# Attention and mixture of experts on eight cores: a score stack for each batch, one-hot maxima, rotary copies on the engines

## The chip, the cores and the metric

One Trainium2 chip, eight cores that run the same program on different data: each has 4 of the 32 batches of 256 tokens. The metric is the device time in microseconds of the slowest core; three runs of the kernel before had a median of 143.78 us. TensorE is called PE below, VectorE DVE, ScalarE ACT, GpSimd POOL; SyncE's queue is SP. PEld is TensorE's weight load.

## What is computed

A layer with attention and a routed feed-forward part, each followed by a residual sum and a norm (D 128, 16 heads of 8, 32 rotary dimensions shared by all heads, 8 experts and a shared one of width 256, the two best experts of each token):

```python
c_kv = x @ W_kv_down
k_rope = rotary(c_kv @ W_k_rope); q_rope = rotary(x @ W_q_rope)
scores = einsum('bqhd,bkhd->bhqk', q, k) + einsum('bqr,bkr->bqk', q_rope, k_rope)[:, None]
w = softmax(where(causal, -inf, scores / scale))
x = layernorm(x + (einsum('bhqk,bkhd->bqhd', w, v) @ W_o))
h = gelu(einsum('td,edf->tef', xt, Wu)); y = einsum('tef,efd->ted', h, Wd)
moe = einsum('ted,te->td', y, top2_weights(softmax(xt @ Wg)))
x = layernorm(x + gelu(xt @ W1) @ W2 + moe)
```

## The kernel before

Every f32 product is made of three f16 products: an operand is split into a rounded part (hi) and the rest (lo), and PE adds hi x hi, hi x lo and lo x hi. So nearly every matmul operand passes through a rounding on ACT and a subtraction on DVE or POOL.

**Scores.** For each batch a *stack* in SBUF holds, for each of 16 heads, the query and key columns: 96 rows of the rotary part (the same for all heads), 24 rows of the head's own part in its three hi/lo products, and 2 rows for the maxima. `round_rope` and `split_rope` make the rotary rows. `spread_rope` (line 469) copies them to some heads on ACT or DVE; for batches 1 to 3 it fills four heads, and `spread_rows` (line 505) copies these to the other twelve by one DMA of 1152 KB. `stack_heads` (lines 491, 495) moves the head rows by DMAs of 64 KB. There are three stacks for four batches (`ST_BUFS`), so batch 3 waits (`stack_free`) for the last score matmul of batch 0.

**Two passes over the scores.** `max_group` (lines 647, 651) makes masked scores of two or four heads with the queries on the partitions, and `reduce_max` (line 1020) on DVE takes their negative maxima, 12 groups per batch. `transpose_max` turns the maxima, ACT and DVE split them into hi and lo (`copy_max`, `split_max`), and `stack_max` (line 558) puts them into the stack's last two rows by two DMAs; the keys' rows there hold ones. `score_group` (line 674) then computes the scores again with the keys on the partitions and the maxima subtracted by those rows. `exp_group` (line 841, ACT) takes exponentials, `mask_group` (line 932, POOL) masks the diagonal blocks, `values_step` (line 693) multiplies with the values, which stand with a column of ones in `v_pad`. Batch 0 has its maxima in two pieces of 8 heads, the others in one:

```python
                if not later:

                    pe.wait_ge(st_max[FIRST_PIECE[n] + piece], MAX_STACKED)
                    if n == 0:
                        pe.wait_ge(ld_ones, 16)
```

**Behind the scores.** `copy_av`, `transpose_av`, `normalise`, `transpose_attn`, `copy_attnT`, `project_out`, `residual`, the first norm (`moments1`, `variance1`, `deviation1`, `norm1`), `transpose_x1`, `router`. Then for each of 9 experts `up`, two gelus on ACT (lines 887 and 888, f16 and f32), `split_hidden` (line 434) on DVE or POOL, `down`, and `add_expert` (line 1112) on DVE. The weights `wide` arrive in six thirds (`load_wide`), are rounded and scaled by ACT (lines 810, 812) and split on POOL or DVE (`wide_lo`, line 407).

**Order.** Five tables of words `step:batch:part@bank` are run through in their order, one per engine; `@bank` is one of seven PSUM banks, and PE waits until the bank's last reader is done. An engine never passes a waiting step, and neither do the DMA queues of SP and ACT. Names that come in the prediction: `rotate` (line 1014) multiplies with cosine and sine, `add_rope` adds the products, `place_values` writes `v_pad`, `split_qk` and `split_ckv` make low parts, `wide_hi` rounds the wide weights.

## Time and profile before

| what | value |
|---|---|
| median of three runs | 143.78 us (143.26 to 145.75) |
| the profiled execution | 144.24 us |
| its span, first to last instruction, slowest core | 142.4 us |
| spans of the eight cores | 138.7 to 142.4 us |
| PE, DVE, ACT, POOL busy | 86%, 70%, 72%, 59% of the span |
| mean granted TensorE clock of the slowest core | 0.936 |

The profile is of the slowest core. Its times start at the first instruction; what the execution's time has beyond the span lies around it. A busy share is a mean over stages with different bounds: the windows below tell them apart. The granted clock is 1.00 at 2.4 GHz and 0.50 at 1.2 GHz.

### The profile page before, as it was taken

To read this page: it belongs to the slowest core of one execution; us is meant where nothing else is said; L and a number is where in the kernel's file an instruction comes from. 1 tells how busy PE (TensorE), PEld (TensorE's weight loads), DVE (VectorE), ACT (ScalarE), POOL (GpSimd) and SP (SyncE) were. 2 spreads that over 40 slices of the span, in tenths; PEclk is the share of its full clock that TensorE was granted. 3 is DMA by queue.
4 is the path that set the end of the run, shared out by engine and by line. 5 is a ranking of instruction groups with operands and counts; after the bars stand their busy time and mean duration, and the time that the engine had idled before them with its cause. 6 is when DMAs were issued, how large, how long until landed. Compare 5 with 4: busy or idle time off the path is not lost.

```text
span 142.4 us, 3937 instructions; the slowest of 8 cores (138.7 to 142.4 us)
## 1 busy us (share of the span) xinstructions
PE 122.2 (86%) x1480; PEld 92.9 (65%) x1480; DVE 99.8 (70%) x274; ACT 102.8 (72%) x205; POOL 83.7 (59%) x150
## 2 busy tenths in 40 slices
PE   6575987847993899999999999999999999999920
PEld 4344753624651647766876677889999889999910
DVE  0479889971987058969962452499578999898850
ACT  3375969472463667795999999789988968958702
POOL 7360220920131483796769975659999865987632
PEclk9999999595599569999999999999999999999998
DMA  4634568999965039930000000000000100100011
GB/s 118 188 100 104 103 133 123 220 239 186 192 179 172 13 82 208 190 81 0 5 5 5 0 0 7 0 0 7 0 0 5 36 5 0 37 5 0 5 39 37
DMA packets 7684, 10.07 MB, mean 71 GB/s; under 512 B 690, under 2 KB 5906, under 8 KB 7666
## 3 DMA queue, kind: packets, MB, share of 16 engines
q1 hardware_dynamic: 6090, 6.94, 23.0%
q10 hardware_dynamic: 1576, 2.88, 8.7%
q8 instruction: 12, 0.20, 0.6%
q14 instruction: 6, 0.05, 0.1%
HBM read 4.12 MB, written 0.52 MB: 33 GB/s over the span
## 4 chain that ended last, share of the span: by engine, by line
PE 62%; DMA 12%; DVE 11%; issue 5%; ACT 4%; POOL 2%; SPq 2%; ACTq 1%; POOLq 0%; DVEq 0%
PE banks L580 28%; PE avbank L693 9%; PE banks L674 9%; DMA stacks<-stacks 7%; PE banks L651 6%; PE banks L647 5%; DVE tokens L1112 5%; DMA wa_in<-w_attn 3%; DMA stacks<-qk 2%; PE banks L702 1%; ACT stacks L469 1%; SPq L495 1%; DVE hid_lo L434 1%; DVE wa_lo L984 1%; ACTq L495 1%
## 5 line engine op out<-in xcount | busy, mean ns | idle before, releaser
L841 ACT ACTIVATE probs<-banks 128x512 f32<-128x512 f32 x48 | 25.4, 601 | 14.5 <-PE banks L674 14.5
L1020 DVE TENSOR_REDUCE neg_max<-banks 128x2 f32<-128x512 f32 (+1 forms) x48 | 30.2, 681 | 7.1 <-PE banks L651 7.0
L932 POOL TENSOR_SCALAR_AFFINE_SELECT probs<-probs 128x256 f32<-128x256 f32 (+1 forms) x48 | 23.0, 497 | 20.2 <-ACT probs L841 18.8
L434 POOL TENSOR_TENSOR hid_lo<-wide_in,hid_hi 128x512 f16<-128x512 f32 x24 | 27.8, 1181 | 5.8 <-ACT wide_in L888 5.8
L580 PE MATMUL banks<-wide_hi,hid_hi 128*128 128x128 f16 x144 | 25.1, 219 | 0.1
L580 PE MATMUL banks<-wide_lo,hid_hi 128*128 128x128 f16 x144 | 25.1, 219 | 0.0
L580 PE MATMUL banks<-wide_hi,hid_lo 128*128 128x128 f16 x144 | 25.1, 219 | 0.0
L887 ACT ACTIVATE hid_hi<-banks 128x512 f16<-128x512 f32 x36 | 22.2, 616 | 3.3 <-PE banks L580 3.1
L1112 DVE SCALAR_TENSOR_TENSOR tokens<-banks,gates,tokens 128x128 f32<-128x128 f32 x64 | 19.4, 344 | 7.3 <-PE banks L580 5.7
L888 ACT ACTIVATE wide_in<-banks 128x512 f32<-128x512 f32 x36 | 22.4, 623 | 0.0
L647 PE MATMUL banks<-causal,ident_bf 128*128 128x256 bf16 (+1 forms) x48 | 17.0, 354 | 4.2 <-DMA stacks<-stacks 2.0
L651 PE MATMUL banks<-stacks 120*128 120x256 f16 (+1 forms) x128 | 20.3, 269 | 0.0
L580 PE MATMUL banks<-x1T_hi,wide_hi 128*128 128x256 f16 x72 | 19.7, 273 | 0.0
L580 PE MATMUL banks<-x1T_hi,wide_lo 128*128 128x256 f16 x72 | 19.6, 273 | 0.0
L580 PE MATMUL banks<-x1T_lo,wide_hi 128*128 128x256 f16 x72 | 19.6, 273 | 0.0
L674 PE MATMUL banks<-stacks 122*128 122x128 f16 (+1 forms) x128 | 15.4, 265 | 3.9 <-issue 3.9
L693 PE MATMUL avbank<-probs,v_pad 128*32 128x256 f32 (+1 forms) x256 | 15.4, 342 | 0.1
L651 PEld LDWEIGHTS banks<-stacks 120*128 120x128 f16 x128 | 12.6, 109 | 3.9 <-issue 1.4
L674 PEld LDWEIGHTS banks<-stacks 122*128 122x128 f16 x128 | 10.5, 104 | 7.2 <-issue 5.0
L580 PEld LDWEIGHTS banks<-wide_hi,hid_hi 128*128 128x128 f16 x144 | 14.1, 98 | 0.8 <-issue 0.5
L580 PEld LDWEIGHTS banks<-wide_lo,hid_hi 128*128 128x128 f16 x144 | 14.1, 98 | 0.2
L580 PEld LDWEIGHTS banks<-wide_hi,hid_lo 128*128 128x128 f16 x144 | 14.1, 98 | 0.0
(135 smaller groups left out, 242.1 us busy)
## 6 DMA issues: line engine op xcount, KB each, us to landing
stacks<-stacks SPq DMA_DIRECT2D x3, 1152.0 KB, 10.1
wide_in<-w_up ACTq DMA_DIRECT2D x3, 384.0 KB, 4.6
wide_in<-w_down ACTq DMA_DIRECT2D x3, 384.0 KB, 7.6
stacks<-qk SPq DMA_DIRECT2D x17, 64.0 KB
xT_in<-x_turned SPq DMA_DIRECT2D x4, 128.0 KB, 4.9
tokens<-x SPq DMA_DIRECT2D x1, 512.0 KB, 13.8
stacks<-qk ACTq DMA_DIRECT2D x7, 64.0 KB
out<-tokens SPq DMA_DIRECT2D x3, 128.0 KB, 1.8
```

The costliest lines, as they stand in the source:

```text
L434: engine.tensor_tensor(hid[LO][:, e, :], hid_full[:, e, :], hid[HI][:, e, :], ALU.subtract).then_inc(semaphores["split_hidden"], 1)
L580: mm = pe.matmul(to, stationary[a], moving[b], start=start and j == 0, stop=stop and j == 2)
L647: pe.matmul(scores[:, :, t * P:keys], ident_bf[:, :], causal[:, :].unsqueeze(1).to_broadcast([P, nh, P]), start=True, stop=False, skip_gro ...
L651: mm = pe.matmul(scores[:, a, :], q[:, h0 + a, t * P:keys], k[:, h0 + a, 0:keys], start=False, stop=(a == nh - 1), skip_group_check=True)
L674: mm = pe.matmul(bank[:, a * width:(a + 1) * width], k[:, h, kt * P:(kt + 1) * P], q[:, h, kt * P:T], start=True, stop=True)
L693: mm = pe.matmul(avbank[32 * j:32 * j + 32, part, cols], v_pad[:, n % V_BUFS, kt, h, :], p_cols, start=(s == 0), stop=(s == N_AV - 1), ski ...
L841: act.activation(probs[:, g, :], bank_of["score_group", n, g], ACT.Exp, scale=SCORE_SCALE).then_inc(act_exp, 1)
L887: act.activation(hid[HI][:, e, :], of, ACT.Gelu, scale=UNSCALE)
L888: act.activation(hid_full[:, e, :], of, ACT.Gelu, scale=UNSCALE).then_inc(act_gelu, 1)
L932: pool.affine_select(out=block_of, in_=block_of, compare_op=ALU.is_ge, fill=0.0, base=0, pattern=[[0, heads], [1, P]], channel_multiplier= ...
L1020: dve.tensor_reduce(maxima(n)[:, t, piece, first:first + nh], bank_of["max_group", n, g].rearrange("p (h k) -> p h k", h=nh), AX_X, ALU.ma ...
L1112: dve.scalar_tensor_tensor(tokens[:, n, t, :], of[:, t * D:(t + 1) * D], gates[:, n, t, e - 1:e], tokens[:, n, t, :], ALU.mult, ALU.add).t ...
```

## The change

There is a stack, a set of rotary rows and of `qk` for every batch, and `stack_free` and its waits are gone. The rounded head parts are written once by ACT as a pair and copied to their old places by a new step `repeat_qk` (DVE for batch 0, POOL for the others), so that each head DMA moves whole rows of 512 elements. For batch 0 the maxima's DMAs go: each score matmul is followed by a second one into the same columns, whose stationary side is a one-hot column of `selector`, repeated over 128 columns, and whose moving side is `max_rows`, with hi in rows 0 and up and lo in rows 32 and up. The rotary rows of batch 0 are copied by engines in quarters, of batch 1 in halves, and only batches 2 and 3 are spread by the big DMA. Max groups run by quarters of the heads. Scaling the wide weights is a step of its own (`wide_scale`, ACT or POOL), as is `copy_xT`. Four of the loads of wide weights stay on ACT's queue, two go to SP's. `tokens` takes the place of `xT_in` and is laid out in pairs of neighbouring tokens. The values have three buffers. All five orders are new.

```diff
+LO_ROWS = 32
...
-Q_HI, K_LO, Q_LO, K_HI = range(4)
+Q_HI, K_LO, Q_LO, K_HI, HI_PAIR = range(5)
-ST_BUFS, V_BUFS = 3, 2
...
-MAX_GROUPS = [(t, h, 4 >> t) for half in range(2) for t in range(NT)
-              for h in range(half * NH // 2, (half + 1) * NH // 2, 4 >> t)]
+MAX_GROUPS = [(t, h, 4 >> t) for quarter in range(4) for t in range(NT)
+              for h in range(quarter * NH // 4, (quarter + 1) * NH // 4, 4 >> t)]
...
+V_BUFS = 3
+MAX_DIRECT = [0]
...
-SHARED_STEPS = ["wide_lo", "split_x", "add_rope", "split_rope", "split_hidden"]
+SHARED_STEPS = ["repeat_qk", "wide_lo", "split_x", "add_rope", "split_rope", "split_hidden"]
-SPREAD_DMA = [1, 2, 3]
-SPREAD_HEADS = [[(0, NH // 4)] if n in SPREAD_DMA else [(0, NH // 2), (NH // 2, NH)] for n in range(NB)]
+SPREAD_DMA = [2, 3]
+SPREAD_PARTS = [4, 2, 2, 2]
+SPREAD_HEADS = [[(0, NH // 4)] if n in SPREAD_DMA else
+                [(i * NH // parts, (i + 1) * NH // parts) for i in range(parts)] for n, parts in enumerate(SPREAD_PARTS)]
...
 PE_ORDER = """
-    down_project:2:0@4 keep_warm:0:1 project_rope:1:0@3 down_project:3:0@0 project_qk:1:0@6 project_v:1:0@1
+    down_project:2:0@4 down_project:3:0@3 project_qk:1:0@0 project_rope:1:0@6 project_rope:2:0@1
...
-        blank = sb("blank", [P, 512], BF16)
+        blank = sb("blank", [P, P], BF16)
+        blanks = blank[:, :].unsqueeze(1).to_broadcast([P, NT, P])
...
-        qk = sb("qk", [P, 2, 4, T], F16)
+        qk = sb("qk", [P, NB, 6, T], F16)
-        rope_rows = sb("rope_rows", [ROPE_ROWS, 2, 2, T], F16)
-        stacks = sb("stacks", [P, ST_BUFS, NH, 2, T], F16)
+        rope_rows = sb("rope_rows", [ROPE_ROWS, NB, 2, T], F16)
+        stacks = sb("stacks", [P, NB, NH, 2, T], F16)
-        max_rows = parts("max_rows", [NH, sum(MAX_PIECES), T])
+        max_rows = sb("max_rows", [LO_ROWS + NH, sum(MAX_PIECES), T], F16)
+        selector = sb("selector", [LO_ROWS + NH, NH], F16)
...
-        tokens = sb("tokens", [P, NB, NT, D])
+        tokens = xT_in[:, :, :].rearrange("p b (t d) -> p b t d", t=NT)
...
-        x_tiles = x.rearrange("b (t p) d -> p b t d", p=P)
-        out_tiles = out.rearrange("b (t p) d -> b p t d", p=P)
+        x_tiles = x.rearrange("b (p t) d -> p b t d", p=P)
+        out_tiles = out.rearrange("b (p t) d -> b p t d", p=P)
...
+            def repeat_qk(n, j):
+                engine.wait_ge(act_qk_hi, n + 1)
+                engine.tensor_copy(qk[:, n, Q_HI:K_HI + 1:K_HI - Q_HI, :], qk[:, n, HI_PAIR:HI_PAIR + 2, :]
+                                   ).then_inc(semaphores["repeat_qk"], 1)
...
+        def input_steps(engine, engine_copy, times, scaled, turned):
+            def wide_scale(n, j):
+                which, third = divmod(j, NX // THIRD)
+                e = slice(third * THIRD, (third + 1) * THIRD)
+                engine.wait_ge(ld_wide[j], 16)
+                times(wide_in[:, which, e, :], wide_in[:, which, e, :], W_SCALE).then_inc(scaled, 1)
+            def copy_xT(n, j):
+                engine.wait_ge(ld_x[n], 16)
+                engine_copy(xT[HI][:, n, :], xT_in[:, n, :]).then_inc(turned, 1)
...
             def spread_rope(n, part):
-                stack_free(engine, n)
-                row = rope_rows[:, n % 2].rearrange("p s t -> p (s t)")
+                row = rope_rows[:, n].rearrange("p s t -> p (s t)")
                 engine_copy(
-                    stacks[0:ROPE_ROWS, n % ST_BUFS, first:end].rearrange("p h s t -> p h (s t)"),
+                    stacks[0:ROPE_ROWS, n, first:end].rearrange("p h s t -> p h (s t)"),
                     row.unsqueeze(1).to_broadcast([ROPE_ROWS, end - first, 2 * T])).then_inc(done, 1)
...
-        def stack_free(engine, n):
-
-            wait(engine, pe_score, (n - ST_BUFS + 1) * N_GROUPS)
...
             def load_tokens(n, j):
+                for b in range(NB):
+                    sp.wait_ge(*made["split_x", b, 0])
                 sp.dma_start(tokens[:, :, :, :], x_tiles).then_inc(ld_tokens, 16)
...
             def stack_max(n, j):
-                stack_free(sp, n)
                 at, heads = FIRST_PIECE[n] + j, NH // MAX_PIECES[n]
-                for part, done in [(HI, act_max), (LO, dve_max_lo)]:
+                for part, first, done in [(HI, 0, act_max), (LO, LO_ROWS, dve_max_lo)]:
                     sp.wait_ge(done, at + 1)
                     row = MAX_ROWS + part
-                    sp.dma_start(stacks[row:row + 1, n % ST_BUFS, j * heads:(j + 1) * heads, 0, :],
-                                 max_rows[part][0:heads, at, :]).then_inc(st_max[at], 16)
+                    sp.dma_start(stacks[row:row + 1, n, j * heads:(j + 1) * heads, 0, :],
+                                 max_rows[first:first + heads, at, :]).then_inc(st_max[at], 16)
 
...
-                if len(SPREAD_HEADS[n]) == 2:
-                    if g % HALF == 0:
-                        pe.wait_ge(*made["spread_rope", n, g // HALF])
-                elif g == 0:
-                    pe.wait_ge(*made["spread_rope", n, 0])
-                elif MAX_GROUPS[g][1] >= SPREAD_HEADS[n][-1][1]:
+                t, h0, nh = MAX_GROUPS[g]
+                starts = [first for first, _ in SPREAD_HEADS[n]]
+                if t == 0 and h0 in starts:
+                    pe.wait_ge(*made["spread_rope", n, starts.index(h0)])
+                elif n in SPREAD_DMA and t == 0 and h0 == SPREAD_HEADS[n][-1][1]:
                     pe.wait_ge(st_spread[n], SPREAD_STACKED)
-                t, h0, nh = MAX_GROUPS[g]
...
             def score_group(n, g, bank):
                 piece, later = divmod(g, N_GROUPS // MAX_PIECES[n])
-                if not later:
-                    pe.wait_ge(st_max[FIRST_PIECE[n] + piece], MAX_STACKED)
-                    if n == 0:
-                        pe.wait_ge(ld_ones, 16)
                 kt, first, heads = SCORE_GROUPS[g]
                 width = T - kt * P
-                q, k = (stacks[0:STACK_ROWS, n % ST_BUFS, :, side, :] for side in range(2))
+                if n in MAX_DIRECT:
+                    if not later:
+                        pe.wait_ge(dve_max_lo, FIRST_PIECE[n] + piece + 1)
+                    if g == 0:
+                        pe.wait_ge(pool_consts, 9)
+                    rows = MAX_ROWS
+                else:
+                    if not later:
+                        pe.wait_ge(st_max[FIRST_PIECE[n] + piece], MAX_STACKED)
+                    if g == 0:
+                        pe.wait_ge(ld_ones, 16)
+                    rows = STACK_ROWS
+                q, k = (stacks[0:rows, n, :, side, :] for side in range(2))
+                at = FIRST_PIECE[n] + piece
+                in_piece = NH // MAX_PIECES[n]
                 for a, h in enumerate(range(first, first + heads)):
-                    mm = pe.matmul(bank[:, a * width:(a + 1) * width], k[:, h, kt * P:(kt + 1) * P], q[:, h, kt * P:T],
-                                   start=True, stop=True)
+                    to = bank[:, a * width:(a + 1) * width]
+                    mm = pe.matmul(to, k[:, h, kt * P:(kt + 1) * P], q[:, h, kt * P:T],
+                                   start=True, stop=n not in MAX_DIRECT)
+                    if n in MAX_DIRECT:
+                        chosen = selector[0:LO_ROWS + in_piece, h % in_piece:h % in_piece + 1]
+                        mm = pe.matmul(to, chosen.to_broadcast([LO_ROWS + in_piece, P]),
+                                       max_rows[0:LO_ROWS + in_piece, at, kt * P:T], start=False, stop=True)
                 mm.then_inc(pe_score, 1)
...
-                    mm = three(bank[:, t * P:(t + 1) * P], [part[:, t * P:(t + 1) * P] for part in attnT], wo)
+                    mm = three(bank[:, t * P:(t + 1) * P], [part[:, t::NT] for part in attnT], wo)
...
             def wide_hi(n, j):
                 which, third = divmod(j, NX // THIRD)
-                act.wait_ge(ld_wide[j], 16)
                 e = slice(third * THIRD, (third + 1) * THIRD)
-                act.mul(wide[HI][:, which, e, :], wide_in[:, which, e, :], W_SCALE).then_inc(act_wide_hi, 1)
-                act.mul(wide_in[:, which, e, :], wide_in[:, which, e, :], W_SCALE).then_inc(act_wide_hi, 1)
+                act.wait_ge(*made["wide_scale", 0, j])
+                act.copy(wide[HI][:, which, e, :], wide_in[:, which, e, :]).then_inc(act_wide_hi, 1)
...
+            pool.memset(max_rows[:, :, :], 0.0).then_inc(pool_consts, 1)
+            pool.memset(selector[:, :], 0.0).then_inc(pool_consts, 1)
+            pool.wait_ge(pool_consts, 7)
+            for part, row in enumerate([0, LO_ROWS]):
+                pool.affine_select(out=selector[:, :], in_=selector[:, :], compare_op=ALU.not_equal, fill=1.0, base=-row,
+                                   pattern=[[-1, NH]], channel_multiplier=1).then_inc(pool_consts, 1)
+                pool.wait_ge(pool_consts, 8 + part)
...
             def clear_values(n, j):
-                pool.memset(v_pad[:, :, :, :, :], 0.0).then_inc(pool_pads, 1)
-                pool.wait_ge(pool_pads, 4)
+                pool.memset(v_pad[:, n], 0.0).then_inc(pool_pads, 1)
+                pool.wait_ge(pool_pads, 3 + 2 * n + 1)
                 for quad, heads in enumerate(QUADS):
                     at_col = 9 * quad + SUMCOL if quad < 3 else SUMCOL
                     step = heads[1] - heads[0]
-                    for buf in range(V_BUFS):
-                        ones = pool.memset(v_pad[:, buf, :, heads[0]:heads[3] + 1:step, at_col:at_col + 1], 1.0)
+                    ones = pool.memset(v_pad[:, n, :, heads[0]:heads[3] + 1:step, at_col:at_col + 1], 1.0)
                 ones.then_inc(pool_pads, 1)
```

SP's queue, from the last head rows of batch 1 to the last maxima (`stacks<-stacks` is the DMA of `spread_rows`, `max_rows` that of `stack_max`). Before:

```order
L491 DMA stacks<-qk 8x16x256
L505 DMA stacks<-stacks 96x3x2048
L558 DMA stacks<-max_rows_hi 1x8x256
L558 DMA stacks<-max_rows_lo 1x8x256
L550 DMA tokens<-x 128x8x128
L505 DMA stacks<-stacks 96x3x2048
```

and now:

```order
L590 DMA xT_in<-x 128x4x256
L534 DMA stacks<-qk 8x8x512 x2
L583 DMA stacks<-ones_rows 2x64x256
L534 DMA stacks<-qk 8x8x512
L512 DMA wide_in<-w_up 128x768 x2
L544 DMA stacks<-stacks 96x3x2048
L534 DMA stacks<-qk 8x8x512 x2
L597 DMA stacks<-max_rows 1x16x256 x2
L544 DMA stacks<-stacks 96x3x2048
```

The spreading DMA of batch 1 and the four DMAs of batch 0's maxima are gone; the first of the two spreading DMAs left is batch 2's, behind two loads of weights, and batch 3's stands behind the two DMAs of batch 1's maxima.

DVE, from the last quarter of batch 0's reductions into batch 1's (`neg_max` is `reduce_max`, `stacks<-rope_rows` is `spread_rope`). Before:

```order
L1020 TENSOR_REDUCE neg_max<-banks 128x2 x4
L1014 TENSOR_TENSOR rope_products<-banks,rope 128x512
L984 SCALAR_TENSOR_TENSOR qk<-banks,qk 128x256 x2
L1020 TENSOR_REDUCE neg_max<-banks 128x4
L984 SCALAR_TENSOR_TENSOR max_rows_lo<-banks,max_rows_hi 8x256
```

and now:

```order
L441 TENSOR_TENSOR rope_rows<-rope_sum,rope_rows 32x256
L443 TENSOR_TENSOR rope_rows<-rope_sum,rope_rows 32x256
L1066 TENSOR_REDUCE neg_max<-banks 128x4
L500 COPY stacks<-rope_rows 96x2048
L500 COPY stacks<-rope_rows 96x4096
L1030 SCALAR_TENSOR_TENSOR qk<-banks,qk 128x256 x2
L1066 TENSOR_REDUCE neg_max<-banks 128x2 x2
```

The copies of the first four heads of batch 2 and of the last eight of batch 1 have come between the reductions of batch 0.

ACT, from the last exponentials of batch 0 to the first of batch 1 (`probs<-banks` is `exp_group`). Before:

```order
L841 ACTIVATE probs<-banks 128x512 x6
L810 ACTIVATE wide_hi<-wide_in 128x768
L812 ACTIVATE wide_in<-wide_in 128x768
L841 ACTIVATE probs<-banks 128x512
L848 COPY av_sb<-avbank 128x512
```

and now:

```order
L879 ACTIVATE probs<-banks 128x512 x3
L500 COPY stacks<-rope_rows 96x2048
L936 ACTIVATE v_pad<-banks 128x4x3x8 x2
L936 ACTIVATE v_pad<-banks 128x2x4x8
L886 COPY av_sb<-avbank 128x512
L856 CAST wide_hi<-wide_in 128x768 x2
L879 ACTIVATE probs<-banks 128x512 x3
```

The copy of batch 3's first four heads and the values of batch 3 now stand between the two batches' exponentials on ACT, and the copy of batch 0's average ahead of batch 1's first exponential.

## Rows read from the trace of the kernel before

**Rows 1.** Windows: start:end, us, busy us of PE, PEld, DVE, ACT, POOL; clock, DMA.
```profile
17.60:48.00 30.40, 22.25 (x184) 13.12 (x185) 22.38 (x41) 17.15 (x30) 7.59 (x10) 0.79 0.84 172
48.00:83.30 35.30, 35.30 (x438) 23.62 (x435) 23.84 (x68) 29.77 (x61) 26.76 (x52) 0.94 0.28 58
83.30:136.00 52.70, 52.34 (x718) 47.78 (x714) 41.17 (x135) 44.42 (x98) 40.30 (x58) 1.00 0.03 10
```

**Rows 2.** Chain of waits, 19.87 to 57.38 us: start, us, engine and line.
```profile
19.87 1.91 ACT stacks L469
21.80 10.08 DMA stacks<-stacks
32.01 0.58 PE banks L647
...
36.38 0.21 PE banks L647
36.60 0.43 PE banks L651 x2
...
43.95 2.85 issue
...
57.26 0.11 PE banks L647
57.38 0.22 PE banks L651 x2
```

**Rows 3.** Windows, columns as above, of three stretches between events.
```profile
9.30:18.92 9.62, 7.32 (x106) 5.57 (x107) 8.49 (x20) 6.93 (x12) 1.74 (x3) 1.00 0.53 133
...
18.92:43.08 24.16, 18.86 (x156) 10.96 (x153) 19.20 (x36) 14.53 (x23) 7.29 (x10) 0.79 0.93 178
54.41:85.33 30.92, 30.92 (x413) 21.77 (x414) 21.52 (x70) 27.73 (x57) 23.44 (x49) 1.00 0.25 52
```

**Rows 4.** Timeline of DVE: start, us, line, operation.
```profile
9.70 1.39 DVE L451 CAST rope_rows<-rope_sum 64x256 f16<-64x256 f32 x3
...
18.92 4.26 DVE L1020 TENSOR_REDUCE neg_max<-banks 128x4 f32<-128x512 f32 x7
...
41.79 1.29 DVE L1020 TENSOR_REDUCE neg_max<-banks 128x2 f32<-128x512 f32 x2 [0.31 <-PE banks L651]
```

**Rows 5.** Timeline of ACT: start, us, line, operation.
```profile
47.42 3.04 ACT L841 ACTIVATE probs<-banks 128x512 f32<-128x512 f32 x6 [3.33 <-PE banks L674]
...
85.33 0.60 ACT L887 ACTIVATE hid_hi<-banks 128x512 f16<-128x512 f32 x1
```

**Rows 6.** Groups by line and form: busy us, mean ns; idle before.
```profile
L469 DVE COPY stacks<-rope_rows 96x2048 f16<-96x2048 f16 x1 | 0.7, 690 | 4.1 <-PE banks L674 4.1
L469 DVE COPY stacks<-rope_rows 96x4096 f16<-96x4096 f16 x1 | 1.2, 1212 | 0.0
L412 DVE TENSOR_TENSOR xT_lo<-xT_in,xT_hi 128x256 f16<-128x256 f32 x1 | 0.4, 425 | 0.0
L1014 DVE TENSOR_TENSOR rope_products<-banks,rope 128x512 f32<-128x512 f32 x4 | 2.8, 688 | 1.8 <-PE banks L615 1.8
L932 POOL TENSOR_SCALAR_AFFINE_SELECT probs<-probs 128x512 f32<-128x512 f32 x16 | 9.8, 637 | 0.7
L407 POOL TENSOR_TENSOR wide_lo<-wide_in,wide_hi 128x768 f16<-128x768 f32 x5 | 8.2, 1643 | 7.5 <-ACT wide_in L812 7.4
L810 ACT ACTIVATE wide_hi<-wide_in 128x768 f16<-128x768 f32 x6 | 5.0, 838 | 0.0
L848 ACT COPY av_sb<-avbank 128x512 f32<-128x512 f32 x4 | 2.3, 586 | 1.1 <-PE avbank L693 1.1
```

**Rows 7.** Line 505, the row copies' DMAs, from issue to landing.
```profile
DMA to landing us min/median/max: 9.0/10.1/14.9
```

**Rows 8.** Line 434 on DVE: durations; then its group by form.
```profile
L434 DVE TENSOR_TENSOR hid_lo<-wide_in,hid_hi x12: 658/692/1695, 86.4 to 131.8; 128x512 f16<-128x512 f32 x12
...
L434 DVE TENSOR_TENSOR hid_lo<-wide_in,hid_hi 128x512 f16<-128x512 f32 x12 | 11.8, 995 | 0.7 <-ACT wide_in L888 0.7
```

More of the change, by code:

```diff
@@ L142 @@
[L142 to L145 removed]
+    copy_ckv:1:0 stack_heads:0:0 copy_ckv:2:0 round_rope:0:0 copy_ckv:3:0 place_values:0:0 copy_hi_qk:1:0
@@ L146 @@
+    copy_hi_x1:3:0 gelu:2:1 gelu:2:2 gelu:2:3 gelu:2:4 gelu:2:5 gelu:2:6 gelu:2:7 gap_tanh:2:0 gap_tanh:3:0
+    gelu:2:8 gelu:3:0 gelu:3:1 gelu:3:2 gelu:3:3 gelu:3:4 gelu:3:5 gelu:3:6 gelu:3:7 gelu:3:8 norm2:1:0
+    norm2:2:0 norm2:3:0 norm2:3:1
 """
 DVE_ORDER = """
[L148 to L150 removed]
@@ L499, in spread_rows @@
+                for group, slot in groups:
+                    engine.dma_start(to[rows[group]].rearrange("p h s t -> p h (s t)"),
+                                     of[:, slot:slot + 2, :].rearrange("p s t -> p (s t)")
+                                     ).then_inc(st_heads[n][half], 16)
             def spread_rows(n, j):
```

279 lines of the change are left out of this document (140 added, 139 removed).

## Prediction

> **What bounds the kernel now.** I read the windows of long stretches first [rows 1]. TensorE (PE) is busy for 35.30 of 35.30 us from 48.0 to 83.3 and for 52.34 of 52.70 us from 83.3 to 136.0, so behind 48 us the program is a queue of PE work. Between 17.6 and 48.0 it is busy for only 22.25 of 30.40 us, at a granted clock of 0.79, and no other engine is full either (DVE 22.38, ACT 17.15, POOL 7.59). The time to be had lies there. The chain of waits says what holds that stretch up [rows 2]: ACT's copy of the first four heads' rotary rows of batch 1 (1.91 us), then 10.08 us of DMA that copies them to the other twelve heads, then at 32.01 the max group of batch 1 that needed them. At 43.95 PE waits 2.85 us more, for the two DMAs that bring the maxima of batch 0's second half. Both waits leave PE at the lower of its two levels: two matmuls of a max group take 0.43 us at 36.60 and 0.22 us at 57.38, the mask in front of them 0.21 against 0.11, so a group of two heads costs 0.64 us at 1.2 GHz and 0.33 at 2.4. The third thing is DVE: its 24 maximum reductions of batches 0 and 1 and what stands between them keep it busy for 19.20 us between the first reduction at 18.92 and the last of batch 1, which ends at 43.08 (41.79 + 1.29) [rows 3, 4]. From batch 1's first exponential (54.41) to the first gelu (85.33) ACT is busy for 27.73 of 30.92 us [rows 3, 5]; that stage is ACT's, with 3.2 us of waits in it.
>
> **The change, stage by stage.** I follow the same four points through the new orders, with durations of this profile.
>
> *To the first reduction.* Before it DVE loses add_rope, three rounding casts, place_values:1, rotate:2, split_rope:1 and one copy of eight heads; it gains three copies of four heads, three split_x, split_qk:2, split_ckv:3 and repeat_qk:0. Four heads cost 0.69 us on DVE and eight 1.21, a subtraction of 256 columns 0.42, a rotation 0.69 [rows 6], the casts 1.39 [rows 4]. Removed: 0.42 + 1.39 + 0.6 (place_values, three small operations, under 0.42 each) + 0.69 + 0.84 + 1.21 = 5.1. Added: 3 x 0.69 + 3 x 0.42 + 0.84 + 0.42 + 0.4 = 5.0. The 0.4 is repeat_qk, 512 f16 columns, which no row shows; the copy of 2048 f16 columns at 0.69 bounds it above, zero below. The work is the same; of the 1.1 us that DVE idles there (8.49 busy of 9.62 [rows 3]) most can go, or none where the head rows come late. I take 18.0 for 18.92. The repeats on POOL (0.64 to 1.64 us each, by the mask of 512 columns and the subtraction of 768 [rows 6]) feed only the head rows of batches 1 to 3, which are needed some ten microseconds later.
>
> *To the end of batch 1's reductions.* Batch 1 no longer waits for a DMA of rows. The DVE work between the two ends is the 19.20 shown, plus a rotation (0.69), split_rope (0.84), a copy of four heads (0.69) and one of eight (1.21), less split_ckv (0.42) and split_qk (0.84): 21.4 us. DVE becomes the bound of the stage, which ends at 39.4 instead of 43.08. The one-hot matmuls are 32, as many as batch 0's score matmuls: 16 of 256 columns and 16 of 128. At 0.11 us for 256 columns (half of the 0.22 for two [rows 2]) and half that for 128 they add 2.6 us of PE, 5.3 at the low level. They are hidden as long as DVE paces the stage: a group of two heads takes PE 0.33 and DVE 0.60 (seven reductions in 4.26 [rows 4]). What they replace, batch 0's four small DMAs, was worth between nothing (the first piece's was covered by the wait for copied rows, behind which PE's scores stood) and the 2.85 us shown with the low level after it.
>
> *To the first exponential of batch 1.* DVE needs three reductions, split_max and split_rope:3 (1.8 + 0.42 + 0.84) to 42.5. Then ACT copies the first four heads of batch 3 (1.9, as at 19.87 [rows 2]) to 44.4, places values (0.6), copies the average (0.59) and rounds two of the six parts of the wide weights (2 x 0.84 [rows 6]) to 47.3. POOL scales these weights now; no row shows that, so 0.64 to 1.64 us by the same two rows of POOL, and ACT may wait up to 0.9 of it. I take 47.4 against 54.41: 7.0 earlier.
>
> *To the first gelu.* Of the 27.73 us of ACT work shown, one pair of rounding and scaling (1.68) and one copy of the average (0.59) leave the stretch: 25.5, so 72.9 without waits. One wait is the crux. Batch 3's four heads are ready at 44.4, and SP then issues the 1152 KB for its other twelve. Such a copy took 9.0, 10.1 and 14.9 us [rows 7]; all three ran beside other loads. Now the wide weights are in by then, and 1152 KB at the 172 GB/s of the early stretch [rows 1] are 6.9 us, an estimate and the lower end. PE needs the rows at max_group:3:3, which it reaches at 51 to 52 (DVE: 42.5, eleven reductions, normalise, split_max and one more). Queued behind that group on PE are eight more, two values steps and the transpose for which copy_attnT:0 waits; behind copy_attnT on ACT stand all exponentials of batch 2. ACT comes to it at 55.6 (twelve exponentials at 0.51, six in 3.04 [rows 5], a copy, a pair of 1.68). From the landing to the transpose PE needs about 4 us at the high level (six groups of 0.33, three of 0.44, values) and 7.6 at the low. So ACT waits nothing at a landing of 51.4, 1.9 to 5.5 us at 53.5 (9.0) and 3.0 to 6.6 at 54.6 (10.1). I take 1.9, the shortest row at the high level: first gelu at 74.8 against 85.33, 10.5 us earlier.
>
> *Behind it.* The last 57.07 us (142.4 less 85.33) are PE's stage and the tail, and the same matmuls remain; the new order there I cost at nothing, within -1 and +5.5 (below). Stores and the token load by pairs of rows are off the path: the tokens are issued near 20 us and wanted by the first residual, behind 55.
>
> Sum: 74.8 + 57.1 = 131.9 us of span, and 1.84 around it (144.24 against 142.4), is 133.7 beside the profiled 144.24. The median shown, 143.78, lies 0.46 under that, so I forecast **133.2 us**. A difference of 2% either way is about what a measurement of this kernel can tell from no change.
>
> **The rivals.** *Batch 3's copy decides.* The 1.9 us become 6.6 at a landing after 10.1 us with PE at its low level, and 11.4 at the 14.9 row: 137.9 and 142.7. For it speaks that SP issues the copy behind stack_max:1 and that ACT makes the four heads late; against it, that fewer loads run by then.
>
> *DVE binds the last stage.* It takes 17 split_hidden of 36 now, before 12. Their row shows 0.66 us at least, 0.69 in the middle and 1.70 at most [rows 8]. If all 17 took 1.70, DVE's 41.17 busy us of that stage [rows 1], less 11.8 for the twelve, plus 28.9, are 58.2, above the 52.7 of the stage: 5.5 later, 138.7. The Trainium skill ("SBUF — State Buffer", section "SBUF: two separate sides") says that a DVE operation with two SBUF inputs and a GpSimd operation that reads SBUF share a port pair under an exclusive lock, and that the later one blocks until the other ends; the spread from 0.69 to 1.70 agrees with it. Against this rival: POOL loses five subtractions of its own, and the twelve had a mean of 0.995.
>
> *Slower: PE stays at 1.2 GHz through the early stage.* Place: 18 to 47 us. PE has about 22 us of work there at the high level (33 max groups 12.1, batch 0's scores with one-hot 5.3, about 4.6 of values, projections and transposes). DVE's pace leaves it idle for a third of the time, and the same stretch stood at a granted clock of 0.79 before. At 1.2 GHz throughout, the 22 become 44 in 29 us: 15 us later, 148. With half of the work there it is 33, 4 us later: 137. It makes the kernel slower by 2% from nine tenths of that work at the low level. Against it: between its waits PE came back to the high level each time (0.22 for two at 57.38 [rows 2]).
>
> *The front's gain doesn't arrive*, because what feeds the last stage runs PE dry: batch 1's x1 is transposed only behind six down projections of batch 0. Price: up to batch 1's nine ups, 54 matmuls at 0.11, 5.9 us: 139.
>
> **How the numbers follow.** Forecast, 131 to 136: 0.57. Below 131 (no wait in ACT's stage, 131.3, and a little of the last stage): 0.10. Batch 3's copy: 0.16, a quarter of it above 140.9. DVE in the last stage: 0.06. PE dry: 0.05. PE slow: 0.06, two thirds of it past 2%. Within 2% (140.9 to 146.7) are 0.04 of the copy's and 0.04 of the last three, past it 0.04, so faster has 0.88. The range of 129.5 to 139.5 holds the forecast, the case under it and most of the copy's.
>
> **What would show it.** The first gelu stands at 73 to 77 us of the span and batch 1's first exponential at 46 to 49; the reductions of batches 0 and 1 run in a row and end by 41; no DMA of rows stands in the chain of waits before 45 us; PE is as full in the last stage as now. I am wrong if the granted clock in 18 to 48 us is below 0.79, if PE waits for stacks<-stacks at batch 3 for over 4 us, or if the stretch from the first gelu to the end is longer than 59 us.

## The result and the profile after

The changed kernel takes **150.19 us** (median of 4 runs, 148.72 to 150.71) where the kernel before took 143.52 in the same series (142.78 to 145.75): a ratio of 1.045, 95% interval 1.0353 to 1.0548. The forecast was 133.2 and faster; the kernel is 4.5% slower. Ratios, here and below, leave out executions in which one die was disturbed or the time was over 1.5% above the kernel's fastest, while medians take all. The profiled execution has a span of 147.9 us on its slowest core, core 1.

The windows of after, cut at the points of the forecast (columns as in [rows 1]):

```profile
24.00:32.00 8.00, 7.01 (x48) 3.20 (x47) 7.81 (x14) 6.04 (x12) 3.60 (x5) 1.00 1.12 152
32.00:40.00 8.00, 7.12 (x53) 4.23 (x51) 5.62 (x11) 1.32 (x3) 0.00 (x0) 0.83 1.06 184
40.00:48.00 8.00, 4.82 (x36) 2.06 (x34) 2.49 (x5) 2.69 (x4) 4.88 (x4) 0.71 0.86 206
48.00:56.00 8.00, 8.00 (x41) 3.65 (x40) 4.02 (x8) 3.50 (x7) 4.84 (x7) 0.60 0.23 70
56.00:64.00 8.00, 8.00 (x72) 4.92 (x72) 4.88 (x8) 4.41 (x8) 5.47 (x4) 0.79 0.36 96
64.00:90.65 26.65, 26.65 (x372) 18.97 (x370) 17.55 (x53) 25.58 (x52) 22.95 (x46) 1.00 0.06 19
90.65:147.90 57.25, 50.14 (x692) 46.90 (x689) 42.77 (x145) 43.72 (x98) 35.69 (x57) 0.96 0.04 11
```

The last stage, from the first gelu at 90.65, is 57.25 us long; before it was 57.07. So all but 0.2 us of the loss lies ahead of it, where the first gelu is 5.3 us later than before [rows 5], and in that part one stretch stands out: from 32 to 40 us POOL does nothing and ACT 1.32 us; from 40 to 48 PE is busy for 4.82 of 8; from 48 to 56 PE is full again but at a granted clock of 0.60, most of it at the low level, where two matmuls of a max group take 0.43 us instead of 0.22 (compare [rows 2]).

The chain of waits of after says what POOL and ACT stood for (start, us, what):

```profile
24.52 4.27 SPq L534
28.84 14.20 DMA wide_in<-w_up
43.12 2.15 POOL wide_in L1021
45.27 0.61 POOL probs L976
45.92 0.66 PE avbank L744 x8
46.58 0.33 PE banks L684
46.90 0.43 PE banks L688 x2
47.33 0.59 PE avbank L744 x8
47.92 0.33 PE banks L721
48.24 0.32 PE banks L725
```

In [rows 2] the chain held a copy of rotary rows here; that one is gone. In its place stands the load of the wide weights, issued by SP at 28.84, behind eighteen DMAs of head rows, of which the last took 4.27 us to issue; it landed 14.20 us later. Behind it are POOL's scaling, POOL's mask, and PE at the low level: a causal matmul, a score (L721) and a one-hot matmul (L725) at 0.32 to 0.33 each. POOL's and then ACT's own rows (start, us; in brackets the idle time before and its releaser):

```profile
29.04 2.92 POOL L976 TENSOR_SCALAR_AFFINE_SELECT probs<-probs 128x256 f32<-128x256 f32 x4
43.12 2.15 POOL L1021 TENSOR_SCALAR wide_in<-wide_in 128x768 f32<-128x768 f32 x1 [11.15 <-DMA wide_in<-w_up]
45.23 1.22 POOL L976 TENSOR_SCALAR_AFFINE_SELECT probs<-probs 128x512 f32<-128x512 f32 x2
```
```profile
33.00 3.88 ACTq L512 DMA_DIRECT2D wide_in<-w_down  x3
36.93 1.08 ACT L879 ACTIVATE probs<-banks 128x512 f32<-128x512 f32 x2 [5.24 <-PE banks L725]
45.31 0.83 ACT L856 CAST wide_hi<-wide_in 128x768 f16<-128x768 f32 x1 [7.06 <-POOL wide_in L1021]
65.02 1.57 ACT L879 ACTIVATE probs<-banks 128x512 f32<-128x512 f32 x3
```

Four masks of batch 0 are done at 31.96; the fifth stands 11.15 us behind a scaling that has nothing to do with it. ACT stands 7.06 us at `wide_hi`, with batch 0's seventh exponential behind it. Batch 1's first exponential comes at 65.02, before at 54.41 [rows 5]; the forecast was 47.4.

### The profile page after: what moved, and what is told of

The parts are those of the page before. It is cut to its first block, busy times and chain, and to the rows that moved or that the text cites. A ratio compares the mean times of both kernels' runs of the same rounds, so it can differ in the third digit from the quotient of the medians.

```text
span 147.9 us, 4001 instructions; the slowest of 8 cores (143.5 to 147.9 us)
## 1 busy us (share of the span) xinstructions
PE 131.2 (89%) x1512; PEld 97.3 (66%) x1512; DVE 101.6 (69%) x273; ACT 102.4 (69%) x213; POOL 89.8 (61%) x160
## 4 chain that ended last, share of the span: by engine, by line
PE 49%; ACT 12%; DMA 12%; DVE 10%; SPq 7%; issue 5%; POOL 3%; ACTq 1%; POOLq 0%; DVEq 0%
PE banks L619 23%; DMA wide_in<-w_up 10%; PE banks L721 6%; SPq L534 6%; PE avbank L744 6%; DVE xT_in L1158 5%; PE banks L688 5%; PE banks L684 4%; ACT hid_hi L925 3%; ACT wide_in L926 3%; ACT probs L879 3%; DMA wa_in<-w_attn 2%; PE banks L725 2%; POOL wide_in L1021 1%; DVE stacks L500 1%
## 5 line engine op out<-in xcount | busy, mean ns | idle before, releaser
L448 POOL TENSOR_TENSOR hid_lo<-wide_in,hid_hi 128x512 f16<-128x512 f32 x19 | 22.3, 1191 | 11.8 <-ACT wide_in L926 11.8
L976 POOL TENSOR_SCALAR_AFFINE_SELECT probs<-probs 128x256 f32<-128x256 f32 (+1 forms) x48 | 24.0, 527 | 6.0 <-ACT probs L879 5.7
L925 ACT ACTIVATE hid_hi<-banks 128x512 f16<-128x512 f32 x36 | 24.2, 671 | 4.3 <-PE banks L619 4.2
L926 ACT ACTIVATE wide_in<-banks 128x512 f32<-128x512 f32 x36 | 24.5, 680 | 0.0
L1158 DVE SCALAR_TENSOR_TENSOR xT_in<-banks,gates,xT_in 128x128 f32<-128x128 f32 x64 | 19.4, 345 | 5.1 <-PE banks L619 2.3
L688 PE MATMUL banks<-stacks 120*128 120x128 f16 (+1 forms) x128 | 20.9, 277 | 0.0
L721 PE MATMUL banks<-stacks 122*128 122x256 f16 (+3 forms) x128 | 18.5, 252 | 0.2 <-DVE neg_max L1066 0.2
L448 DVE TENSOR_TENSOR hid_lo<-wide_in,hid_hi 128x512 f16<-128x512 f32 x17 | 12.8, 767 | 4.0 <-ACT wide_in L926 3.9
L721 PEld LDWEIGHTS banks<-stacks 122*128 122x128 f16 (+1 forms) x128 | 10.5, 98 | 5.7 <-issue 1.9
## 6 DMA issues: line engine op xcount, KB each, us to landing
stacks<-stacks SPq DMA_DIRECT2D x2, 1152.0 KB, 14.3
```

What stands on the lines that cost most here:

```text
L448: engine.tensor_tensor(hid[LO][:, e, :], hid_full[:, e, :], hid[HI][:, e, :], ALU.subtract).then_inc(semaphores["split_hidden"], 1)
L688: mm = pe.matmul(scores[:, a, :], q[:, h0 + a, t * P:keys], k[:, h0 + a, 0:keys], start=False, stop=(a == nh - 1), skip_group_check=True)
L721: mm = pe.matmul(to, k[:, h, kt * P:(kt + 1) * P], q[:, h, kt * P:T], start=True, stop=n not in MAX_DIRECT)
L925: act.activation(hid[HI][:, e, :], of, ACT.Gelu, scale=UNSCALE)
L926: act.activation(hid_full[:, e, :], of, ACT.Gelu, scale=UNSCALE).then_inc(act_gelu, 1)
L976: pool.affine_select(out=block_of, in_=block_of, compare_op=ALU.is_ge, fill=0.0, base=0, pattern=[[0, heads], [1, P]], channel_multiplier= ...
```

## Experiments

A ratio is to the kernel before in the same series. From series to series the kernel before took 143.5 to 145.3, so ratios are what is compared. Times of single cores are spans. Experiments go by their numbers: the tenth kernel is that of (10).

**1. Early loads.** The first load goes to ACT's queue at about 8 us, the next two at about 12.5:

```diff
 ACT_ORDER
-  copy_xT:2:0 copy_hi_qk:0:0 ... place_values:0:0 ... round_rope:2:0 load_wide:0:2
+  copy_xT:2:0 load_wide:0:0 copy_hi_qk:0:0 ... place_values:0:0 load_wide:0:1 load_wide:0:2 ... round_rope:2:0
 SP_ORDER
-  stack_heads:2:0 load_wide:0:0 load_wide:0:1 spread_rows:2:0
+  stack_heads:2:0 spread_rows:2:0
```


> Theory A (the wide weights come in late, and GpSimd and ScalarE stand in order behind them): with the first three loads issued from ScalarE's queue at about 8 to 14 us, GpSimd's idle of 11.15 us ahead of the first scaling goes, batch 1's first exponential moves from 65.0 to 48 to 53 us, and the time falls from 150 to 134 to 140 us, below the kernel before (143.5). Rival B (the one-hot matmuls of batch 0 and the low clock they run at hold TensorE): the idle goes, but batch 1's first exponential stays later than 58 us and the time above 145. Rival C (transfers are the bound of this stage, whichever comes first): the wide weights land early, the heads and the copy of batch 2 land later by as much, TensorE waits for them instead, and the time stays within 146 to 151.

145.49 us, ratio 0.994 (0.988 to 0.999): level with the kernel before, and by the ratios 5% gained on the changed one. The standing is gone, but the forecast isn't reached; batch 1's first exponential came at 54.1 to 61.3 us over the cores, between what theory A and rival B say. The cores differ by 7 us, and the windows say why, first of core 0 (span 137.1), then of core 1 (span 144.2):

```profile
16.00:24.00 8.00, 7.27 (x71) 5.26 (x71) 7.04 (x14) 5.98 (x12) 2.50 (x4) 1.00 0.64 142
24.00:64.00 40.00, 39.03 (x365) 23.63 (x369) 34.90 (x61) 27.92 (x53) 28.76 (x35) 1.00 0.59 123
```
```profile
16.00:24.00 8.00, 5.11 (x56) 4.01 (x54) 7.35 (x14) 5.74 (x13) 3.40 (x4) 1.00 0.66 118
24.00:64.00 40.00, 38.44 (x289) 21.58 (x290) 28.97 (x52) 22.29 (x41) 22.11 (x24) 0.83 0.69 129
```

On core 1 PE was drier from 16 to 24 us (5.11 busy; it waited 1.58 us for batch 0's head rows), then got a clock of 0.83, and did 289 matmuls in the 40 us in which core 0 did 365. Even on core 0 PE is busy for 39.03 of 40 us: with the weights early PE itself bounds this stage, which my forecast had given to DVE. The narrower stretch of batch 0's and 1's reductions says the same, from 18 to 41 us on core 0:

```profile
18.00:41.00 23.00, 21.66 (x181) 12.52 (x185) 20.30 (x36) 15.72 (x30) 10.34 (x13) 1.00 0.86 157
```

**2, 3. Late use.** Scaling, rounding and splitting of the first three parts moved behind batch 0's masks and exponentials, with the loads of after (2) and with early loads (3):

```diff
 POOL_ORDER
-  mask_group:0:3 wide_scale:0:0 mask_group:0:4 ... wide_lo:0:0 ... wide_lo:0:1 ... wide_lo:0:2 ... mask_group:0:11
+  mask_group:0:3 mask_group:0:4 ... mask_group:0:11 wide_scale:0:0 wide_lo:0:0 wide_lo:0:1 wide_lo:0:2
```


> The loads stay where the change put them; only the scaling and rounding of the first three parts moves behind batch 0's masks and exponentials on GpSimd and ScalarE. Theory A: batch 0 no longer stands behind the weights; batch 1's first exponential comes at 52 to 57 us (the moved work of some 4 us on ScalarE now stands ahead of it) and the time is 137 to 143. Rival B: no more than 2 us off 150. Rival C: since no transfer is moved, the time falls as by theory A, to 137 to 143; only the first experiment tells C from A.

> Early loads and late use together. Theory A: the two remove the same wait, so this is within 2 us of the better of the two alone, 134 to 140. Rival B: above 145. Rival C: as the second experiment, no better than it.

157.66 (1.088, 1.079 to 1.098) and 156.16. All three theories missed the second kernel; of the third, rival B's "above 145" and rival C's "as the second" came true, but for a reason of my edit that neither names. The chain of the second kernel:

```profile
30.61 21.13 DMA stacks<-stacks
62.33 3.23 POOL wide_lo L420 x2
65.56 4.21 POOL wide_in L1020 x2
```

I had heaped over 12 us of POOL's work on the weights in front of batch 1's masks, and batch 2's copied rows came late besides. This doesn't speak against the standing; it says that the work has to be strewn between the masks, as the change strews it.

**4. Without one-hot matmuls.** `MAX_DIRECT = []`, and `stack_max:0:0`, `stack_max:0:1` back on SP's queue.

> The changed kernel with batch 0's maxima written to the stacks again (two transfers of 8 KB for each half, on SyncE's queue) and no one-hot matmuls. Theory A: SyncE's queue gets a wait for batch 0's maxima ahead of the heads and of the wide weights, which come no earlier: 149 to 154, not faster. Rival B: TensorE loses 24 moving matmuls at the low clock, the time falls to 146 or less.

155.98, ratio 1.076 (1.069 to 1.084). Rows of its chain:

```profile
25.04 3.62 SPq L597
28.71 11.73 DMA stacks<-max_rows
49.75 5.25 DMA stacks<-max_rows
```

Transfers of 8 KB took 11.73 and 5.25 us on a queue full of head rows, and PE waited 19.5 us for the two. What the one-hot matmuls replace would be dear in this kernel. The edit has a side effect: SP waits for these maxima and issued the two loads of weights 1.3 us later (30.10 for 28.84 on the profiled cores), so not all of the loss need be the maxima's.

**5 to 8. Loads behind the heads; keeping PE busy; later loads on SP.** (5) puts `load_wide:0:0` behind `place_values:0:0` and `load_wide:0:1` behind `spread_rope:0:3` on ACT; (6) adds four matmuls on a blank tile to the eight at `keep_warm:0:1` and three at each of three places between batch 0's max groups; (7) moves `load_wide:0:3` to `0:5` from ACT to SP behind `stack_heads:3:1`; (8) is all of it.

> The first two wide loads go out on ScalarE's queue at about 14 and 16 us, behind batch 0's heads instead of ahead of them. Theory D (the late weights cost twice: the standing of 7 to 11 us on GpSimd and ScalarE, and the low TensorE clock that follows it; loading them ahead of the heads took the standing away, but the heads came later, TensorE went dry at 17 to 24 us, and on part of the cores the clock fell there): no standing, no dry TensorE, granted clock 0.9 or more in 24 to 48 us on most cores, all cores near the 137 us of the best core of the first experiment, 137 to 141 in time. Rival C (transfers bound the stage): whatever is put first, 144 to 147. Rival E (batch 0's own work, one-hot matmuls among it, is too long whatever the clock): the slowest core stays at 143 or more though its clock is above 0.9.

> The fifth kernel and 13 more matmuls on a blank tile (0.11 us each at the high clock) between batch 0's maxima groups, where TensorE waits for reductions, so that it is dry for less time. Theory D: the clock in 24 to 40 us rises to 1.00 on all cores, and the time falls by 1 to 5 us against the fifth. Rival C or E: the added 1.5 us of TensorE work lengthens the stage, 0 to 2 us slower than the fifth.

> The fifth kernel with the three loads of the second half of the wide weights moved from ScalarE's queue (where issuing them took 3.88 us in the changed kernel, 1.55 in the first experiment) to SyncE's, behind the last heads. ScalarE's own instructions behind them start up to 2 to 4 us earlier. Theory D: 0 to 3 us faster than the fifth, since batch 0's exponentials stand behind these issues. Rival: SyncE's queue issues them later (after 34 us), they land at 50 us or later, and GpSimd's scaling of them stands ahead of batch 1's masks: 2 to 6 us slower than the fifth.

> The sixth and the seventh edit together. Theory D: 136 to 139, faster than the kernel before by 3 to 5%. Rivals: no better than the fifth.

149.67 (1.039, 1.031 to 1.047, from two runs), 149.46 (1.037, 1.029 to 1.044), 146.93 and 148.07. Theory D's way of mending fell: 4 us worse than the first experiment instead of better, and keeping PE busier bought nothing. The seventh edit gave 2.7 on the fifth, but without an interval.

More falls with it. In all four kernels, on all eight profiled cores, POOL scales the first part without any wait for its load, as on core 4 of (5):

```profile
30.58 2.15 POOL L1020 TENSOR_SCALAR wide_in<-wide_in 128x768 f32<-128x768 f32 x1
```

So the standing is gone here too, and (5) and (6) still take the changed kernel's time. What the first experiment bought is then not the standing alone. In (5) two loads went out at 10.5 to 13.6 us and the third at 22.8 to 25.9, in (1) all three by 13. From 24 to 32 us the DMA share was 1.02 on core 4 of (5) and 0.84 on the same core of (1), and from 32 to 40 the clocks there were 0.71 and 1.00. That fits what rival C names, transfers that bound the stage, though not its 144 to 147 us; no run takes transfers and clock apart.

**9, 10. One-hot matmuls over 128 rows.** In the timeline of the changed kernel's core 0 at the full clock, scores of 120 rows and one-hot matmuls of 40 rows alternate (start, us, operation; 40x256 is rows by columns of the moving side):

```profile
37.91 0.27 PE L721 MATMUL banks<-stacks 120*128 120x256 f16 x1
38.11 0.28 PE L725 MATMUL banks<-max_rows,selector 40*128 40x256 f16 x1
38.33 0.28 PE L721 MATMUL banks<-stacks 120*128 120x256 f16 x1
38.54 0.28 PE L725 MATMUL banks<-max_rows,selector 40*128 40x256 f16 x1
```

They start 0.21 us apart, not the 0.11 of [rows 2] on which my price rested. The edit pads both tiles with zeros to 128 rows:

```diff
-        max_rows = sb("max_rows", [LO_ROWS + NH, sum(MAX_PIECES), T], F16)
-        selector = sb("selector", [LO_ROWS + NH, NH], F16)
+        max_rows = sb("max_rows", [P, sum(MAX_PIECES), T], F16)
+        selector = sb("selector", [P, NH], F16)
...
-                        mm = pe.matmul(to, chosen.to_broadcast([LO_ROWS + in_piece, P]),
-                                       max_rows[0:LO_ROWS + in_piece, at, kt * P:T], start=False, stop=True)
+                        mm = pe.matmul(to, chosen.to_broadcast([P, P]),
+                                       max_rows[:, at, kt * P:T], start=False, stop=True)
```


> The changed kernel with its one-hot matmuls over 128 rows (selector and maxima padded with zeros) instead of 40; loads and orders as in the changed kernel. In the traces a score matmul of 120 rows and a one-hot matmul of 40 rows that alternate start 0.21 us apart for 256 columns and 0.16 for 128, at the high clock, where two score matmuls in a row start about 0.11 and 0.08 apart. Theory F (a weight load of a different number of rows doesn't run beside the matmul before it): with 128 rows the spacing falls to 0.11 and 0.08, batch 0's scoring on TensorE from some 12 us to 6, and the time from 150 by 2 to 5 us, for the standing behind the wide weights stays. Rival G (the spacing comes from the two matmuls adding into one place in the bank): spacing and time unchanged, 149 to 151.

> The first experiment (early wide loads) with one-hot matmuls over 128 rows. Theory F: TensorE, which works without a break from 36 to 60 us on the best core of the first experiment, loses some 6 us of work there: 138 to 142 (first experiment 145.5). Rival G: 145 to 147. If the spacing falls but the time doesn't, TensorE's clock is what holds the stage.

Alone on the changed kernel (9): 145.51, ratio 1.009 (1.005 to 1.014). With early loads (10): **139.81**, ratio 0.970 (0.965 to 0.975), ahead of both kernels. The same place in the timeline of the tenth kernel, core 4:

```profile
37.12 0.27 PE L720 MATMUL banks<-stacks 120*128 120x256 f16 x1
37.23 0.27 PE L724 MATMUL banks<-max_rows,selector 128*128 128x256 f16 x1
37.34 0.27 PE L720 MATMUL banks<-stacks 120*128 120x256 f16 x1
37.46 0.27 PE L724 MATMUL banks<-max_rows,selector 128*128 128x256 f16 x1
```

0.11 apart, with more rows and as many instructions. G falls, since both matmuls still add into one place. F's forecast holds, though not its wording: 128 rows are also a different number than 120. For 128 columns the spacing is 0.06, not the 0.08 of the expectation. The records of the weight loads show where the time went, first of the changed kernel, then of the tenth, to be read with the rows above:

```profile
38.54 0.09 PEld L725 LDWEIGHTS banks<-max_rows,selector 40*128 40x128 f16 x1
```
```profile
37.35 0.10 PEld L724 LDWEIGHTS banks<-max_rows,selector 128*128 128x128 f16 x1
```

With 40 rows the load starts together with its own matmul's record (38.54), with 128 rows 0.11 us ahead of it (37.46), beside the score matmul that started at 37.34.

**11. Early loads, no one-hot, maxima by ACT's queue** (`stack_max:0:0` behind `round_rope:2:0`, `stack_max:0:1` behind `wide_hi:0:0`, the ones loaded earlier).

> The first experiment without one-hot matmuls: batch 0's maxima go to the stacks by DMAs on ScalarE's queue (SyncE's is full; there the first of them landed 11.7 us after its issue in the fourth experiment), and the rows of ones are loaded earlier. TensorE has 32 matmuls less. If the one-hot matmuls cost more than the DMAs they replace: below 143. If the DMAs' landing behind the other transfers costs more: 146 to 152. I expect the second, since the 16 DMA engines are busy at that time whatever the queue, with a landing of 3 to 8 us.

148.86, as expected: on the profiled core PE's scores waited 8.7 and 4.3 us. By the medians (145.49 for the first experiment) the matmuls are the better way, over 40 rows already, though without an interval.

**12. The tenth with the late loads on SP.**

> The tenth kernel with the three late wide loads issued by SyncE behind the last heads instead of by ScalarE. 1 to 3 us faster than the tenth (as the seventh was against the fifth): 136 to 141, faster than the kernel before by 2 to 5%. Rival: equal to the tenth within 1.

Median 142.43. The ratio of 0.968 (0.959 to 0.977) goes by two of its six runs, 138.6 and 140.4; the other four took 142.2 to 142.8. It is not shown to be faster than the tenth, and the 2.7 us of the seventh against the fifth isn't confirmed.

**13, 14. What holds the rest?** In the profiled execution of the tenth kernel (143.66 us, the longest of its six) the cores' spans (core, us, clock) run from 133.7 to 141.8:

```profile
core 1: 141.2 us, clock 0.969
...
core 4: 133.7 us, clock 0.988
...
core 7: 141.8 us, clock 0.969
```

On core 1, and so on core 7, the chain holds two rows that core 4's doesn't, an issue of head rows and batch 2's copied rows, for which PE then waited 3.0 us:

```profile
25.20 6.99 SPq L533
...
32.24 18.10 DMA stacks<-stacks
```

So (13) moves `load_tokens` from ahead of batch 3's heads to behind `stack_heads:3:1`, and (14) the loads 3 to 5 behind `copy_max:1:0` as well.

> The tenth kernel (early wide loads, one-hot over 128 rows) with the token load of 512 KB moved on SyncE's queue from ahead of batch 3's heads to behind the last of them. Theory H (what is left is the sharing of the DMA engines in 24 to 44 us: batch 2's copied rows landed 18.1 us after their issue on the slow cores): the heads issue of 7.0 us on SyncE shortens, batch 2's rows land 2 to 3 us earlier, and the time falls from 139.8 to 136 to 139. Rival I (the low clock of the slow cores is from batch 0's heads, which come late there whatever runs later): 139 to 141.

> The same, and the three late wide loads go out on ScalarE's queue behind batch 0's ninth exponential instead of ahead of the fifth, so that 1.1 MB more is out of the way of batch 2's rows. Theory H: 133 to 137. Against it: the late weights land at 50 us or later, and GpSimd's scaling of them stands ahead of batch 1's masks: 138 to 143.

(13): 139.67, ratio 0.967 (0.962 to 0.971). On the slowest profiled core of each, the copies' median landing fell from 12.9 to 8.5 us and the span from 141.8 to 137.7; but in the other five executions of the tenth kernel the slowest core had 137.4 to 138.8 already, and the median time didn't move: theory H isn't borne out by it. All six runs lie between 138.3 and 140.1, and this is the version I would keep. (14): 141.61, though seven of its eight profiled cores end at 132.8 to 134.4; its eighth has the late weights (5.88 us) in its chain. Inconclusive.

**15, 16. How many rows.** The tenth kernel with 64 and 96 rows in place of 128 (one run each).

> The tenth kernel with one-hot matmuls over 64 rows instead of 128. If the weight load has to have as many groups of 32 rows as the matmul ahead of it (score: 120 rows, four groups): spacing 0.21 and 0.16 us as with 40 rows, 144 to 147. If only the 40 rows were too few: 0.11 and 0.08, 138 to 142.

> The same with 96 rows (three groups of 32). By the first reading of the run before, spacing 0.21 and 0.16 us; by the second 0.11 and 0.08.

144.23 with 64 rows, 140.15 with 96. Two rows of each timeline, of core 2 (128 columns, full clock), 64 rows first:

```profile
33.82 0.23 PE L720 MATMUL banks<-stacks 120*128 120x128 f16 x1
33.98 0.23 PE L724 MATMUL banks<-max_rows,selector 64*128 64x128 f16 x1
```
```profile
34.64 0.23 PE L720 MATMUL banks<-stacks 120*128 120x128 f16 x1
34.71 0.22 PE L724 MATMUL banks<-max_rows,selector 96*128 96x128 f16 x1
```

0.16 apart with 40 and 64 rows, 0.06 to 0.07 with 96 and 128. Neither reading as I wrote it: not the same number of groups of 32 rows is needed (96 isn't 120), and 64 is too few.

**17, 18. Scaling on ACT.** The thirteenth and fourteenth kernels with `wide_scale:0:3` and `0:4` on ACT, ahead of their `wide_hi`.

> The thirteenth kernel with the fourth and fifth part of the wide weights scaled by ScalarE (0.84 us each) instead of GpSimd (2.15 us each). If these stand on the path (they are in the chain of the best core at 46 us): 4.2 us leave it and 1.7 come, 1 to 2.5 us faster, 137 to 139. If TensorE or the clock holds the stage: 139 to 141.

> The fourteenth kernel with the same edit. If the scaling holds the stage: 1 to 2.5 us under the fourteenth's 141.6 and its best cores' spans of 133 go to 131 or 132. If what makes the fourteenth slower than its spans say is the late landing of these two parts, ScalarE now waits for them ahead of batch 1's exponentials in GpSimd's place: no gain, 140 to 143.

(17): a median of 143.78; the ratio of 0.966 (0.960 to 0.973) goes by three of twelve runs. (18): 142.18. Neither beats the thirteenth; the eighteenth has cores at 131.9 to 134.4 in its profile (136.37 us), the best of them at the forecast's span of 131.9, but its runs spread from 136.4 to 143.9. Whether POOL's scaling holds the stage stays open.

## Why the prediction was wrong, point by point

- *To the first reduction* (18.0). 19.05 on core 1, 17.35 to 19.05 on all: right to a microsecond.
- *To the end of batch 1's reductions* (39.4, DVE the bound). It failed in the changed kernel: 50.7 (begun at 50.02). The reductions ran nearly in a row until 41.9 and then stood 5.51 us for PE, which stood for POOL. Two things were wrong in this step. I had the wide weights out of the sum, since before they came early; the new order puts two loads behind eighteen head DMAs on SP, and I counted neither the queue ahead of them nor the instructions that stand behind the scaling. My sentence "Now the wide weights are in by then" is where that was said without a row. And the one-hot matmuls were "hidden as long as DVE paces the stage", at 2.6 us. At their measured spacing, 0.43 us for a pair of 256 columns and 0.32 for one of 128, batch 0's 32 scores with one-hot cost 16 x 0.43 + 16 x 0.32 = 12.0 us of PE at the full clock, where I had 2.6 for the one-hot matmuls and as much for the scores: PE becomes the bound, not DVE. With both mended, the last reduction of batch 1 ends near 41 on the tenth kernel's core 4 (clock 1.00 throughout), and DVE is the fuller of the two again:

```profile
18.00:41.00 23.00, 18.68 (x191) 11.93 (x191) 20.90 (x37) 16.10 (x30) 11.26 (x14) 1.00 0.88 163
```

The step's mechanism was right without these two.
- *To batch 1's first exponential* (47.4). 65.02, which is 14.3 us behind the point before, where I had 8.0. All that time PE was full, at a granted clock of 0.75 and with one-hot pairs to do, and ACT waited 8.1 us for it in five waits. The wait that I had put here, up to 0.9 us for POOL's scaling, did not come in the changed kernel: the two parts were scaled by 62.82 and rounded from 63.42. It came earlier, 7.06 us at 38 us, at the rounding of the first part, which no step of mine holds. The price was wrong as well: three scalings took 6.4 us on POOL, 2.14 each, above my upper bound of 1.64. On the tenth kernel's core 4 the point is at 50.87, and there 1.26 us of ACT's wait is POOL's scaling.
- *To the first gelu.* 25.63 us behind the first exponential; forecast 25.5 of work and 1.9 of wait for batch 3's copy. The work is right, the wait I called the crux didn't come; what came, on two cores of the tenth kernel, was a wait of 3.0 us for batch 2's copied rows, which I had not priced.
- *Behind it*: 57.25 for 57.07, as costed. The rival of `split_hidden` on DVE fell: 17 of them have a mean of 0.767 us, not 1.70.

What each edit bought, in ratios to the kernel before: changed 1.045; early loads alone 0.994; full rows alone 1.009; both 0.970. So 5.1% for loading three parts early and 3.6% for the full rows, 7.5% together. That the short rows cost PE time is shown by the spacing; how the late loads cost theirs is shown only in part, since (5) took the standing away and gained next to nothing. The two close all but some 6 us of the 17 between 133.2 and 150.2. Those 6 are open. In the tenth kernel's profiled execution core 4, at 1.00 until 64 us, has a span of 133.7 (forecast 131.9); cores 1 and 7 got 0.79 from 32 to 40 and from 48 to 56 and took 141.2 and 141.8. A low clock went with a long span there and in the first experiment, but it isn't the whole: in another execution of the tenth kernel the slowest core, 137.9 us, had a mean clock of 0.992, above core 4's 0.988. What starts the fall on one core and not on another is not settled either.

The rival "PE stays at 1.2 GHz" named the state rightly, but not its place: in 18 to 48 us the clock was 0.88, better than the 0.79 of before, and none of my three alarms rang. The fall came with the standing and behind it (0.71, 0.60 and 0.79 in the windows from 40 to 64 us). I had put up alarms for the waits I knew.

## What to carry to other kernels

A load that is moved to another queue is priced by what is ahead of it there, and its consumer by everything that stands behind it in order on its engine: here a 384 KB load issued 28.84 us into the program held up masks that don't read it. An added matmul is priced by the spacing of starts in the alternation it will really stand in; a stationary side of 40 rows between sides of 120 nearly doubled it here (0.21 for 0.11 us), and zeros up to 96 or 128 rows took that away. When two causes overlap, undo each alone and both together: either edit alone would have been called a failure to reach the forecast.

## What the hardware did that I had not expected

- A one-hot matmul of 40 or 64 rows between score matmuls of 120 rows started 0.21 us after its neighbour for 256 columns and 0.16 for 128; with 96 or 128 rows 0.11 and 0.06. The extra 0.10 is the time of one weight load (PEld rows of 0.09 to 0.10 us), and by its record the load of 40 rows did not run beside the matmul ahead, where that of 128 did. The Trainium skill ("TensorEngine Tiling (Array Packing)", section "Key Properties") says that changing the tiling mode drains TensorE, and its section "Available Configurations" lists row modes of 128, 64 and 32. The jump between 64 and 96 rows agrees with it. That 40 and 64 rows are run in a mode of 64 rows was not shown.
- Some DMA issues got slow while the DMA engines were busy (share 1.12 and 1.06 in the windows from 24 to 40 us): one head issue on SP took 4.27 us, in the tenth kernel 6.99, against 0.61 for most, and three loads on ACT's queue 3.88, with ACT's own work behind them. What holds an issue up is not shown.
- An 8 KB transfer on SP's queue landed 11.73 us after its issue, in (4).
- Scaling 768 f32 columns took POOL 2.14 us and ACT 0.83; before, POOL's subtraction of as many took 1.64 [rows 6].
